# Moving all three layer normalisations of a fused feed-forward and attention kernel to ScalarE

## The chip, the cores and the metric

The kernel runs on one core of one Trainium2 chip. The metric is the device time of one execution in microseconds, as the median of several runs. Times of rows are microseconds from the start of the span unless they are marked ns.

## The reference

The reference is one block with a feed-forward part, attention and the feed-forward part again (B=16 batches of 512 rows, D=256, float32):

```python
x = x + 0.5 * ffn(layernorm(x))
x = x + attention(layernorm(x))        # 16 heads of 16, rotary q and k, exact softmax
x = x + 0.5 * ffn(layernorm(x))
def layernorm(x): return (x - mean(x)) / sqrt(var(x) + 1e-5)    # over the 256 columns
```

The feed-forward part has a dense 256x256 product and an adapter of rank 64. The adapter is chosen for each batch among 8: the one whose small auto-encoder (an encoder to 64, a relu, a decoder) gives the smallest mean squared error on that batch. So a decision stands between the encoder's products and the adapter's. The three normalisations are called 0, 2 and 1 in the code: s=0 feeds the first feed-forward part, s=2 the attention, s=1 the second feed-forward part.

## The kernel before

A batch of 512 rows is 4 tiles of 128 rows by 256 columns. The work of a batch is cut into stages, and each of the five engines has its own order of stages, written out by hand as lists: tensor_order (line 109), scalar_order (598), vector_order (893), gpsimd_order (1234) and a sync order, each with a begin and an end list. `walk` (1394) calls the begin list, the order once for each of batches 1 to 13, and the end list. In an entry `stage("s1", 0, 7, 1)` the second argument is the batch relative to the loop's, so one round of the loop holds attention of batch b, the end of b-1, the first feed-forward part of b+1 and the first normalisation of b+2. An engine runs its list strictly in order and waits on semaphores, so a stage that waits holds up all behind it on its engine.

The stages that matter here:

- `st` on VectorE, `statistics` (2087): four bn_stats (L2092) and four bn_aggr (L2096) of a 128x256 tile, in two halves.
- `rs` on GpSimd, `deviations` (2245): variance plus epsilon (L2248), then the power -0.5 (L2250), for all four tiles at once; for s=1 alone also the offset, mean times that (L2253) and its sign (L2256).
- `lx`, the normalisation, four instructions of 128x256 in two halves. For s=0 and s=2 it is on VectorE, `normalise` (2098), one scalar_tensor_tensor (L2109), subtract and multiply, written to `xn`. For s=1 it is on ScalarE, `normalise` (1938), one activation (L1946) with scale and bias by row.
- `tr` on TensorE (L1745) transposes `xn`. ScalarE copies the result and, for the feed-forward parts, takes sums on the way (L1964 to L1966, L1969). VectorE or GpSimd makes the low part of the split in two (L2118, L2122, L2271).
- `en`, `gr`, `cost`, `pick`, `dn`, `up`: encoder products (L1761, relu on ScalarE L1977), gram products (L1778, L1780) with their reduction on VectorE (L2131), the cost (L1789), the choice (VectorE, then GpSimd L2321 to L2326), the adapter down (L1802) and up with the dense part (L1821, L1822), and the sum on VectorE (L2175).
- `qk`, `va`, `ro1` to `ro3`, `lift`: projections (L1837, L1847), rotation and split in three parts on VectorE, GpSimd and ScalarE, written to DRAM and read back in the layout `stack`.
- `s1` on TensorE (L1680), scores of which VectorE takes the row maxima (L2076), 1024 reductions. `ms` on VectorE (L2082, L2084) splits the maxima in two, `mt` transposes them (TensorE L1729, ScalarE L1936, two DMAs). `s2` computes the scores again with the maxima subtracted (L1692), ScalarE takes the exponential (L1919), 1024 activations, and `pv` multiplies with the values (L1706).
- `nt`, `ot`, `op`: division and transposes of the attention's output (L1868, L1876), the output projection (L1884), and its sum x2 on VectorE (L2222).

Stage mt of heads 4 to 7 waits for more than the maxima: its bank is free only when VectorE has read the half of the output projection from it (`x2_done` of the batch before). VectorE's order there was

```python
    stage("s1", 0, 7, 0)
    stage("lx", +1, 2, 0)
    stage("s1", 0, 7, 1)
    stage("ms", 0, 1)
    stage("op", -1, 0)
    stage("s1", 0, 8, 0)
    stage("lx", +1, 2, 1)
    stage("op", -1, 1)
```

At the very start BEGIN (1383) runs load, st, rs, lx and tr of batch 0. On ScalarE this comes after it has waited for the encoder's weights and cast them (L2018). TensorE's first group (L1895) transposes the decoder's weights.

Of the kernel before, what the change touches and what calls it, by code (L numbers as in the profile page):

```python
# [108 lines left out]
def tensor_order(stage):  # L109
# [27 lines left out]
    stage("gr", +1, 0, 3)
# [15 lines left out]
    stage("nt", -1, 0)  # L153
    stage("nt", -1, 1)
    stage("s2", 0, 1, 0)
    stage("s1", 0, 6, 0)
    stage("up", +1, 0, 0)
    stage("nt", -1, 2)
    stage("s2", 0, 1, 1)
# [3 lines left out]
    stage("s2", 0, 2, 0)  # L163
    stage("ot", -1)
    stage("s1", 0, 7, 0)
# [10 lines left out]
    stage("tr", +1, 2, 0)  # L176
    stage("tr", +1, 2, 1)
    stage("s2", 0, 4, 0)
# [35 lines left out]
    stage("gr", -1, 1, 0)  # L214
    stage("s2", 0, 9, 0)
    stage("tr", +2, 0, 0)
    stage("s1", 0, 14, 0)
    stage("gr", -1, 1, 1)
    stage("s2", 0, 9, 1)
    stage("tr", +2, 0, 1)  # L220
# [11 lines left out]
def tensor_begin(stage):  # L232
# [14 lines left out]
    stage("tr", 1, 0, 1)  # L247
    stage("tr", 0, 2, 0)
    stage("tr", 0, 2, 1)
    stage("en", 1, 0, 0)  # L250
# [17 lines left out]
    stage("dn", 1, 0)  # L268
    stage("s1", 0, 1, 1)
    stage("s1", 0, 2, 0)  # L270
    stage("s1", 0, 2, 1)
    stage("up", 1, 0, 0)
    stage("s1", 0, 3, 0)
    stage("s1", 0, 3, 1)
    stage("up", 1, 0, 1)
    stage("mt", 0, 0)
    stage("s1", 0, 4, 0)
# [9 lines left out]
    stage("s2", 0, 2, 0)  # L287
    stage("s1", 0, 7, 0)
    stage("s2", 0, 2, 1)
    stage("tr", 1, 2, 0)  # L290
    stage("s1", 0, 7, 1)
    stage("s2", 0, 3, 0)
    stage("pv", 0, 0)
    stage("tr", 1, 2, 1)
    stage("mt", 0, 1)
    stage("s1", 0, 8, 0)
    stage("s2", 0, 3, 1)
    stage("s1", 0, 8, 1)
    stage("s2", 0, 4, 0)
    stage("s1", 0, 9, 0)  # L300
    stage("pv", 0, 1)
    stage("s2", 0, 4, 1)
    stage("s1", 0, 9, 1)
    stage("qk", 1, 0)
    stage("s2", 0, 5, 0)
    stage("s1", 0, 10, 0)
    stage("qk", 1, 1)
    stage("s2", 0, 5, 1)
    stage("s1", 0, 10, 1)
    stage("s2", 0, 6, 0)  # L310
    stage("va", 1, 0)
    stage("s1", 0, 11, 0)
    stage("pv", 0, 2)
    stage("s2", 0, 6, 1)
    stage("s1", 0, 11, 1)
    stage("va", 1, 1)
    stage("s2", 0, 7, 0)
    stage("s1", 0, 12, 0)
    stage("qk", 1, 2)
    stage("mt", 0, 2)  # L320
    stage("s2", 0, 7, 1)
    stage("qk", 1, 3)
    stage("s1", 0, 12, 1)
    stage("pv", 0, 3)
    stage("s2", 0, 8, 0)
    stage("s1", 0, 13, 0)
# [2037 lines left out]
```

## Time and profile before

| | us |
|---|---|
| median of 3 runs | 1786.44 (1784.21 to 1788.15) |
| time of the profiled execution | 1784.44 |
| its span, first to last instruction | 1782.6 |
| TensorE busy | 1703.6 (96%) |
| VectorE busy | 1265.2 (71%) |
| ScalarE busy | 973.0 (55%) |
| GpSimd busy | 497.0 (28%) |

A row of a timeline gives start, duration, engine, line, operation, output and inputs with shapes, how many instructions are merged in it, and in brackets the engine's idle time before it with what released it. Matmuls are pipelined, so their durations overlap and starts are a better measure than ends. PE is TensorE, DVE VectorE, ACT ScalarE, POOL GpSimd.

### The profile page before, as it was taken

To read this page: it belongs to the slowest core of one execution; us is meant where nothing else is said; L and a number is where in the kernel's file an instruction comes from. 1 tells how busy PE (TensorE), PEld (TensorE's weight loads), DVE (VectorE), ACT (ScalarE), POOL (GpSimd) and SP (SyncE) were. 2 spreads that over 40 slices of the span, in tenths; PEclk is the share of its full clock that TensorE was granted. 3 is DMA by queue.
4 is the path that set the end of the run, shared out by engine and by line. 5 is a ranking of instruction groups with operands and counts; after the bars stand their busy time and mean duration, and the time that the engine had idled before them with its cause. 6 is when DMAs were issued, how large, how long until landed. Compare 5 with 4: busy or idle time off the path is not lost.

```text
span 1782.6 us, 26353 instructions
## 1 busy us (share of the span) xinstructions
PE 1703.6 (96%) x9064; PEld 997.6 (56%) x9064; DVE 1265.2 (71%) x2829; ACT 973.0 (55%) x1954; POOL 497.0 (28%) x663
## 2 busy tenths in 40 slices
PE   5878999999999999999999999999999999999987
PEld 4624555556565565656556565655656565554345
DVE  6478786867768686776868677686867868576722
ACT  2326474655637465563746556474655647465551
POOL 2314060421406042140604215060421506023010
PEclk9889999999999999999999999999999999999999
DMA  5343342223334222343422234332233434224300
GB/s 133 48 71 72 37 82 32 62 40 60 72 49 79 35 61 42 61 72 48 76 36 62 43 61 72 48 75 36 61 45 60 72 48 75 32 33 70 44 1 24
DMA packets 96715, 99.37 MB, mean 56 GB/s; under 512 B 19972, under 2 KB 88261, under 8 KB 96453
## 3 DMA queue, kind: packets, MB, share of 16 engines
q1 hardware_dynamic: 93830, 97.16, 32.6%
q8 instruction: 72, 1.18, 0.3%
q10 hardware_dynamic: 2752, 0.54, 0.2%
q14 instruction: 61, 0.50, 0.1%
HBM read 63.54 MB, written 33.55 MB: 54 GB/s over the span
## 4 chain that ended last, share of the span: by engine, by line
PE 84%; DVE 8%; ACT 2%; issue 2%; POOL 2%; DMA 1%; SPq 0%; POOLq 0%; ACTq 0%; DVEq 0%
PE ps L1706 11%; PE ps L1692 11%; PE ps L1680 11%; PE ps L1778 10%; PE ps L1761 10%; PE ps L1780 6%; PE ps L1821 5%; PE ps L1837 5%; PE ps L1822 3%; PE ps L1802 3%; PE ps L1745 2%; PE ps L1847 2%; DVE mx L2076 2%; PE ps L1884 2%; PE ps L1868 2%
## 5 line engine op out<-in xcount | busy, mean ns | idle before, releaser
L2076 DVE TENSOR_REDUCE mx<-ps 128x1 f32<-128x512 f32 x1024 | 655.5, 683 | 258.8 <-PE ps L1680 257.6
L1919 ACT ACTIVATE pr<-ps 128x512 f32<-128x512 f32 x1024 | 557.3, 599 | 386.5 <-PE ps L1692 383.0
L1680 PE MATMUL ps<-stack 96*128 96x512 bf16 x1024 | 316.0, 384 | 12.4 <-DVE mx L2076 8.5
L1692 PE MATMUL ps<-stack 98*128 98x512 bf16 x1024 | 314.6, 384 | 9.2 <-ACT pr L1919 3.3
L1706 PE MATMUL ps<-pr,va 128*32 128x512 f32 x2048 | 247.7, 602 | 2.6 <-ACT pr L1919 2.3
L1692 PEld LDWEIGHTS ps<-stack 98*128 98x128 bf16 x1024 | 82.4, 98 | 184.5 <-issue 106.9
L1680 PEld LDWEIGHTS ps<-stack 96*128 96x128 bf16 x1024 | 95.2, 98 | 156.0 <-DVE mx L2076 50.9
L2321 POOL CAST wdh<-wd_all 128x128 fp32r x32 | 9.5, 297 | 585.2 <-DVE adapter L2165 557.4
L2131 DVE SCALAR_TENSOR_TENSOR ps<-ps,wb,h 128x512 f32<-128x512 f32 x128 | 96.5, 755 | 65.1 <-PE ps L1780 65.1
L1780 PE MATMUL ps<-h,gram_w 128*128 128x512 f32 x256 | 130.6, 592 | 0.0
L1706 PEld LDWEIGHTS ps<-pr,va 128*32 128x32 f32 x2048 | 53.7, 109 | 136.2 <-issue 131.2
L1778 PE MATMUL ps<-xh,w_dh 128*128 128x512 f32 x256 | 121.5, 475 | 6.8 <-DVE ps L2131 4.4
L1761 PE MATMUL ps<-xh,w_eh 128*128 128x512 f32 x256 | 123.6, 483 | 0.9 <-DVE xl L2118 0.9
L2248 POOL TENSOR_SCALAR rs<-mv 128x4 f32<-128x4 f32 x48 | 11.4, 237 | 404.7 <-DVE mv L2096 399.6
L1977 ACT ACTIVATE h<-ps,benc 128x512 f32<-128x512 f32 x128 | 87.1, 693 | 64.1 <-PE ps L1761 64.0
L2277 POOL TENSOR_TENSOR qb<-qb,cst 128x512 f32<-128x512 f32 x64 | 91.4, 1428 | 47.4 <-DVE qs L2191 46.9
L1761 PE MATMUL ps<-xl,w_eh 128*128 128x512 f32 x256 | 101.8, 398 | 0.0
L1761 PE MATMUL ps<-xh,w_el 128*128 128x512 f32 x256 | 101.6, 397 | 0.0
L1778 PE MATMUL ps<-xl,w_dh 128*128 128x512 f32 x256 | 101.2, 395 | 0.0
L1778 PE MATMUL ps<-xh,w_dl 128*128 128x512 f32 x256 | 101.1, 395 | 0.0
L2285 POOL TENSOR_TENSOR qb<-qb,parts 128x512 f32<-128x512 f32 x64 | 78.9, 1233 | 79.0 <-ACT parts L1998 79.0
L1821 PE MATMUL ps<-w_bh,xh 128*128 128x256 f32 x256 | 96.4, 376 | 1.5 <-ACT mid L1984 1.5
(153 smaller groups left out, 2951.5 us busy)
## 6 DMA issues: line engine op xcount, KB each, us to landing
stack<-scratch SPq DMA_DIRECT2D x384, 128.0 KB, 6.3
scratch<-parts SPq DMA_DIRECT2D x64, 384.0 KB, 2.6
xin<-in_L_attn_x_dram SPq DMA_DIRECT2D x15, 512.0 KB, 4.0
out_dram<-x SPq DMA_DIRECT2D x15, 512.0 KB, 8.8
stack<-wu_mT SPq DMA_DIRECT2D x128, 4.0 KB, 1.7
cst<-in_const_dram SPq DMA_DIRECT2D x1, 1024.0 KB
raw<-in_L_ffn_W_dec_dram ACTq DMA_DIRECT2D x1, 512.0 KB, 5.6
pr<-in_L_ffn_W_enc_dram SPq DMA_DIRECT2D x2, 256.0 KB, 7.6
```

The costliest lines, as they stand in the source:

```text
L1680: pe.matmul(bank1[:, t % 2, :], stack[0][0:KB, hd, 128 * t:128 * t + 128], stack[1][0:KB, hd, :], start=True, stop=True).then_inc(s1_full. ...
L1692: pe.matmul(bank2[:, a % 2, :], stack[1][:, 4 * g + a, 128 * t:128 * t + 128], stack[0][:, 4 * g + a, :], start=True, stop=True).then_inc( ...
L1706: last = pe.matmul(bank_o[32 * a:32 * a + 32, :], va[b.odd][:, t, 4 * g + a, :], held(b, n)[:, a, :], start=(t == 0), stop=(t == T - 1))
L1761: last = pe.matmul(bank, w[:, c, 2 * p:2 * p + 2, :].rearrange("p n r -> p (n r)"), x[e][:, c, :], start=(c == 0 and w is w_eh and x is xh ...
L1778: pe.matmul(bank, w[:, c, 128 * p:128 * p + 128], x[e][:, c, :], start=(c == 0 and w is w_dh and x is xh), stop=False)
L1780: pe.matmul(bank, gram_w[:, p, :], h[:, p, :], start=False, stop=True).then_inc(gr_full[f].sem, 1)
L1821: pe.matmul(o, x[e][:, c, 128 * t:128 * t + 128], w[:, c, :], start=(c == 0 and n == 0), stop=False)
L1837: last = pe.matmul(bank, y[:, c, 128 * m:128 * m + 128], x[:, c, :], start=(c == 0 and n == 0), stop=(c == C - 1 and n == 2))
L1919: act.activation(held(b, n)[:, a, :], bank2[:, a % 2, :], ACT.Exp, scale=SCALE).then_inc(ex_done.sem, 1)
L2076: dve.tensor_reduce(mx[:, hd // 4 % 2, e:e + 1], bank1[:, t % 2, :], AX.X, ALU.max).then_inc(mx_done.sem, 1)
L2131: dve.scalar_tensor_tensor(out=bank, in0=bank, scalar=wb2[:, p:p + 1], in1=h[:, p, :], op0=ALU.add, op1=ALU.mult, accum_out=r[e][:, p:p + ...
L2277: pool.tensor_tensor(q[:], q[:], v["cos"][:, S * (k // 2):S * (k // 2) + S], ALU.mult).then_inc(cos_done.sem, 1)
```

## The change

VectorE no longer normalises. ScalarE does it for s=0, 1 and 2 with the activation that s=1 had: out = rs * x + shift. GpSimd makes the shift for each of the three, and shift becomes three buffers. Each s has its own semaphore for it, VectorE's statistics wait for the shift of the batch before, and GpSimd for the normalisation of the batch before. The order lists are written anew in places: every `lx` entry of VectorE goes to ScalarE's list, and many neighbours are swapped. The functions:

```diff
@@ scalar @@
             def normalise(b, s, half):
-                if s == 1:
-                    if half == 0:
-                        act.wait_ge(*shifting.at(b, 1))
-                        if initial(b):
-                            act.wait_ge(*tr_full[0].at(b + 1, C - 1))
-                    for t in range(2 * half, 2 * half + 2):
-                        act.activation(xn[1][:, t, 0:D], middle_x(b)[:, t, :], ACT.Identity, bias=shift[:, t, :], scale=rs[1][:, t, :])\
-                           .then_inc(xn_done[1].sem, 1)
+                src, y = (entry(b), middle_x(b), x1[b.third])[s], xn[1 if s == 0 and slot(b, 0) else s]
+                if half == 0:
+                    act.wait_ge(*shifting[s].at(b, 1))
+                    if s == 2:
+                        act.wait_ge(*ot_full.at(b - 2, C - 1))
+                    elif s == 1 and initial(b):
+                        act.wait_ge(*tr_full[0].at(b + 1, C - 1))
+                    elif s == 0 and not slot(b, 0):
+                        act.wait_ge(*tr_full[2].at(b - 1, C - 1))
+                for t in range(2 * half, 2 * half + 2):
+                    act.activation(y[:, t, 0:D], src[:, t, :], ACT.Identity, bias=shift[s][:, t, :], scale=rs[s][:, t, :])\
+                       .then_inc(xn_done[s].sem, 1)
@@ vector, statistics @@
+                dve.wait_ge(*shifting[s].at(b - 1, 1))
@@ vector @@
-            def normalise(b, s, half):
-                if s == 1:
-                    return
...
-                for t in range(2 * half, 2 * half + 2):
-                    dve.scalar_tensor_tensor(out=y[:, t, 0:D], in0=src[:, t, :], scalar=mv[s][:, t, 0:1],
-                                             in1=rs[s][:, t, :].to_broadcast([128, D]), op0=ALU.subtract, op1=ALU.mult)\
-                        .then_inc(xn_done[s].sem, 1)
@@ gpsimd, deviations @@
                 pool.wait_ge(*mv_done[s].at(b, T - 1))
-                pool.sem_inc(passed, 1)
+                pool.wait_ge(*xn_done[s].at(b - 1, T - 1))
...
-                if s == 1:
-                    pool.wait_ge(*rs_done[1].at(b, 0))
-                    pool.tensor_tensor(shift[:], mv[1][:, :, 0:1], rs[1][:], ALU.mult).then_inc(shifting.sem, 1)
...
+                pool.wait_ge(*rs_done[s].at(b, 0))
+                pool.tensor_tensor(shift[s][:], mv[s][:, :, 0:1], rs[s][:], ALU.mult).then_inc(shifting[s].sem, 1)
+                pool.wait_ge(*shifting[s].at(b, 0))
+                pool.sem_inc(passed, 1)
+                pool.tensor_scalar(shift[s][:], shift[s][:], -1.0, None, ALU.mult).then_inc(shifting[s].sem, 1)
```

The entries of the loop that go to ScalarE, and the moves of the lists of which the prediction speaks (the others are of the same kind):

```diff
@@ scalar_order @@
     stage("s2", 0, 2, 1)
+    stage("lx", +1, 2, 0)
     stage("s2", 0, 3, 0)
     stage("mt", 0, 1)
+    stage("lx", +1, 2, 1)
     stage("s2", 0, 3, 1)
+    stage("s2", 0, 4, 0)
     stage("tr", +1, 2, 0)
     stage("tr", +1, 2, 1)
-    stage("s2", 0, 4, 0)
...
+    stage("en", -1, 1, 2)
     stage("qk", +1, 3)
     stage("s2", 0, 8, 0)
-    stage("en", -1, 1, 2)
     stage("en", -1, 1, 3)
+    stage("lx", +2, 0, 0)
+    stage("lx", +2, 0, 1)
     stage("ro2", +1, 2)
     stage("s2", 0, 8, 1)
@@ tensor_order @@
     stage("tr", +1, 2, 0)
+    stage("s2", 0, 4, 0)
     stage("tr", +1, 2, 1)
-    stage("s2", 0, 4, 0)
...
-    stage("pv", 0, 3)
     stage("s1", 0, 13, 0)
     stage("en", -1, 1, 3)
+    stage("pv", 0, 3)
     stage("s2", 0, 8, 1)
@@ tensor_begin @@
     stage("tr", 1, 0, 1)
+    stage("en", 1, 0, 0)
     stage("tr", 0, 2, 0)
     stage("tr", 0, 2, 1)
-    stage("en", 1, 0, 0)
@@ tensor_end @@
     stage("op", -3, 1)
+    stage("s1", -2, 8, 1)
+    stage("s2", -2, 4, 0)
     stage("tr", -1, 2, 0)
     stage("tr", -1, 2, 1)
-    stage("s1", -2, 8, 1)
-    stage("s2", -2, 4, 0)
...
     stage("gr", -2, 1, 1)
+    stage("tr", -1, 1, 0)
     stage("gr", -2, 1, 2)
-    stage("tr", -1, 1, 0)
     stage("tr", -1, 1, 1)
     stage("gr", -2, 1, 3)
+    stage("en", -1, 1, 0)
     stage("cost", -2, 1)
@@ scalar_begin @@
     stage("mt", 0, 0)
+    stage("lx", 1, 2, 0)
     stage("s2", 0, 0, 0)
@@ sync_order @@
+    stage("ro3", +1, 0)
     stage("mt", 0, 2)
-    stage("ro3", +1, 0)
```

## Rows read from the trace of the kernel before

**Rows 1.** The page: TensorE's busy time, and its busy tenths in 40 slices.

```profile
PE 1703.6 (96%) x9064; PEld 997.6 (56%) x9064; DVE 1265.2 (71%) x2829; ACT 973.0 (55%) x1954; POOL 497.0 (28%) x663
...
PE   5878999999999999999999999999999999999987
```

**Rows 2.** Windows: length, busy time of each engine, granted clock, DMA share, GB/s.

```profile
core 0: us, PE busy (x) PEld busy (x) DVE busy (x) ACT busy (x) POOL busy (x), PEclk, DMA share, GB/s
0.00:111.20 111.20, 77.08 (x323) 54.23 (x323) 64.48 (x164) 24.47 (x46) 35.60 (x46) 0.88 0.40 82
111.20:195.60 84.40, 73.45 (x361) 33.37 (x360) 63.96 (x124) 47.90 (x95) 23.36 (x22) 0.96 0.41 63
817.00:921.10 104.10, 103.60 (x566) 61.74 (x565) 77.82 (x174) 60.46 (x123) 30.66 (x41) 1.00 0.33 57
```

**Rows 3.** Waits of TensorE over the span: us in total, times, longest.

```profile
PE ps L1729 <- DVE x L2222: 6.2, 13, 0.7
...
PE ps L1745 <- DVE xn L2109: 4.2, 2, 3.0
```

**Rows 4.** Timeline of batch 7 around the output projection and both normalisations.

```profile
840.95 0.88 DVE L2109 SCALAR_TENSOR_TENSOR xn<-x,mv,rs 128x256 f32<-128x256 f32 x2 [0.50 <-POOL rs L2250]
...
843.46 0.69 DVE L2222 TENSOR_TENSOR x<-ps,x 128x512 f32<-128x512 f32 x1
...
844.21 0.23 PE L1729 MATMUL ps<-mx_id 128*128 128x128 bf16 x1 [0.45 <-DVE x L2222]
...
846.26 0.69 DVE L2222 TENSOR_TENSOR x<-ps,x 128x512 f32<-128x512 f32 x1
...
849.42 1.04 POOL L2250 TENSOR_TENSOR rs<-rs,power 128x4 f32<-128x4 f32 x1
...
851.21 2.08 ACT L1946 ACTIVATE xn<-x,shift,rs 128x256 f32<-128x256 f32 x4 [1.38 <-POOL shift L2256]
```

**Rows 5.** Groups by line on VectorE, ScalarE and GpSimd: count, busy us, mean ns.

```profile
L2109 DVE SCALAR_TENSOR_TENSOR xn<-x,mv,rs 128x256 f32<-128x256 f32 x68 | 29.5, 479 | 8.7 <-POOL rs L2250 8.7
...
L1946 ACT ACTIVATE xn<-x,shift,rs 128x256 f32<-128x256 f32 x60 | 31.3, 590 | 18.5 <-POOL shift L2256 18.5
...
L2256 POOL TENSOR_SCALAR shift<-shift 128x4 f32<-128x4 f32 x16 | 3.9, 247 | 3.1 <-POOL shift L2253 3.1
L2253 POOL TENSOR_TENSOR shift<-mv,rs 128x4 f32<-128x4 f32 x16 | 3.2, 201 | 1.2
```

**Rows 6.** Timeline of the start: ScalarE's cast and the first transposes.

```profile
11.04 1.05 ACT L2018 CAST w_eh<-pr 128x1024 fp32r<-128x1024 f32 x1 [3.41 <-DMA benc<-in_L_ffn_b_enc_dram]
...
12.59 1.91 PE L1745 MATMUL ps<-cst,xn 128*128 128x128 f32 x8
```

**Rows 7.** Timeline of TensorE: the transposes of x1 of batch 0.

```profile
57.59 1.97 PE L1745 MATMUL ps<-cst,xn 128*128 128x128 f32 x8 [3.01 <-DVE xn L2109]
```

**Rows 8.** Timeline of batch 0: normalisations on VectorE and TensorE's waits behind them.

```profile
113.64 1.67 DVE L2109 SCALAR_TENSOR_TENSOR xn<-x,mv,rs 128x256 f32<-128x256 f32 x4 [0.50 <-POOL rs L2250]
...
115.97 1.21 PE L1680 MATMUL ps<-stack 96*128 96x512 bf16 x2 [1.42 <-DVE mx L2076]
...
163.45 0.66 PE L1745 MATMUL ps<-cst,xn 128*128 128x128 f32 x4 [1.19 <-DVE xn L2109]
```

**Rows 9.** Timeline of TensorE in the drain: two waits for VectorE.

```profile
1578.19 1.06 PE L1745 MATMUL ps<-cst,xn 128*128 128x128 f32 x8 [0.87 <-DVE x L2222]
...
1732.25 0.50 PE L1778 MATMUL ps<-xh,w_dh 128*128 128x512 f32 x1 [1.17 <-DVE ps L2131]
```

**Rows 10.** Timeline of batch 7 around the place of the normalisation of batch +2.

```profile
873.35 1.92 PE L1706 MATMUL ps<-pr,va 128*32 128x512 f32 x16
...
875.02 1.04 POOL L2250 TENSOR_TENSOR rs<-rs,power 128x4 f32<-128x4 f32 x1
...
877.30 0.69 ACT L1977 ACTIVATE h<-ps,benc 128x512 f32<-128x512 f32 x1 [2.34 <-PE ps L1761]
...
880.41 0.60 PE L1692 MATMUL ps<-stack 98*128 98x512 bf16 x2
```

More of the change, by code:

```diff
@@ L375, in tensor_end @@
     stage("up", -4, 1, 0)
-    stage("cost", -1, 0)
     stage("s2", -3, 15, 1)
@@ L379, in tensor_end @@
     stage("s2", -2, 0, 0)
+    stage("cost", -1, 0)
     stage("s1", -2, 5, 0)
@@ L473, in tensor_end @@
     stage("s2", -2, 13, 1)
-    stage("dn", -3, 1)
     stage("s1", -1, 2, 1)
@@ L478, in tensor_end @@
     stage("s2", -2, 14, 1)
+    stage("dn", -3, 1)
     stage("s1", -1, 3, 1)
@@ L499, in tensor_end @@
     stage("s2", -1, 1, 1)
+    stage("nt", -2, 3)
     stage("s1", -1, 6, 1)
@@ L610, in scalar_order @@
     stage("s2", -1, 14, 0)
-    stage("pv", -1, 5)
     stage("dn", -2, 1)
@@ L661, in scalar_order @@
     stage("s2", 0, 9, 0)
-    stage("pv", 0, 3)
     stage("ro2", +1, 3)
@@ L666, in scalar_order @@
     stage("tr", +2, 0, 1)
+    stage("pv", 0, 3)
+    stage("ro3", +1, 3)
     stage("s2", 0, 10, 0)
-    stage("ro3", +1, 3)
     stage("s2", 0, 10, 1)
@@ L679, in scalar_begin @@
     stage("dn", 0, 0)
+    stage("lx", 1, 0, 0)
+    stage("lx", 1, 0, 1)
     stage("tr", 1, 0, 0)
     stage("tr", 1, 0, 1)
+    stage("lx", 0, 2, 0)
+    stage("lx", 0, 2, 1)
     stage("tr", 0, 2, 0)
@@ L728, in scalar_begin @@
     stage("mt", 0, 2)
+    stage("s2", 0, 7, 1)
     stage("qk", 1, 3)
-    stage("s2", 0, 7, 1)
+    stage("pv", 0, 3)
     stage("s2", 0, 8, 0)
@@ L819, in scalar_end @@
     stage("mt", -2, 3)
+    stage("pv", -2, 5)
     stage("s2", -2, 12, 0)
@@ L863, in scalar_end @@
     stage("s2", -1, 12, 0)
-    stage("lx", -2, 1, 1)
+    stage("pv", -1, 5)
     stage("s2", -1, 12, 1)
@@ L932, in vector_order @@
     stage("s1", 0, 8, 0)
-    stage("lx", +1, 2, 1)
     stage("op", -1, 1)
@@ L974, in vector_order @@
     stage("s1", 0, 15, 1)
+    stage("cost", -1, 1)
     stage("ms", 0, 3)
-    stage("cost", -1, 1)
 def vector_begin(stage):
@@ L1116, in vector_end @@
     stage("s1", -2, 7, 1)
-    stage("lx", -1, 2, 0)
     stage("ms", -2, 1)
@@ L1185, in vector_end @@
     stage("s1", -1, 8, 0)
+    stage("op", -2, 1)
+    stage("st", -2, 1, 0)
     stage("s1", -1, 8, 1)
@@ L1239, in gpsimd_order @@
     stage("ro2", +1, 1)
-    stage("zs", -1, 1)
     stage("ro1", +1, 2)
@@ L1261, in gpsimd_begin @@
     stage("rs", 0, 2)
-    stage("zs", 1, 0)
     stage("ro1", 0, 0)
@@ L1268, in gpsimd_begin @@
     stage("ro2", 0, 2)
+    stage("ro1", 0, 3)
+    stage("zs", 1, 0)
     stage("pick", 1, 0)
-    stage("ro1", 0, 3)
     stage("ro2", 0, 3)
@@ L1355, in sync_end @@
 def sync_end(stage):
+    stage("mt", -3, 3)
     stage("ro3", -2, 3)
-    stage("mt", -3, 3)
     stage("mt", -2, 0)
@@ L1453, in macaron @@
         stats, mv, rs = ([sb(f"{n}{s}", [128, T, w]) for s in range(3)] for n, w in (("st", 6), ("mv", 2), ("rs", 1)))
-        shift = sb("shift", [128, T, 1])
+        shift = [sb(f"shift{s}", [128, T, 1]) for s in range(3)]
         h = sb("h", [128, NP, S])
@@ L1542, in macaron @@
         eps_done = [sig(f"eps_done{s}", 1) for s in range(3)]
-        shifting = sig("shifting", 2)
+        shifting = [sig(f"shifting{s}", 2) for s in range(3)]
         xn_done = [sig(f"xn_done{s}", T) for s in range(3)]
@@ L2223, in out_project @@
                    .then_inc(x2_done.sem, 1)
-            do = dict(s1=s1, ms=split_maxima, st=statistics, lx=normalise, tl=low_part, gr=gram, cost=cost, pick=choose, up=up, va=values,
+            do = dict(s1=s1, ms=split_maxima, st=statistics, tl=low_part, gr=gram, cost=cost, pick=choose, up=up, va=values,
                            ro1=swap, ro3=low, nt=natural,
```

319 lines of the change are left out of this document (149 added, 170 removed).

## The prediction

> **What bounds the kernel now.** I read the page first. TensorE is busy for 1703.6 of 1782.6 us, 96%, and in the 40 slices only the first four and the last two show less than 9 tenths [rows 1]. Then I cut the span where ScalarE copies the first transposed maxima of a batch (L1936, every fourth of its 64 instructions), and asked for the busy time between cuts. In the middle a batch lasts 104.1 us. Batch 7 has TensorE 103.6 of 104.1 us busy at a granted clock of 1.00, VectorE 77.8, ScalarE 60.5, GpSimd 30.7 [rows 2]. So the middle is TensorE's, to within half a microsecond a batch by that row, and this change takes no matmul away. What it can win are TensorE's waits and the ragged ends: in the first 111.2 us TensorE is busy for only 77.1 and in the next 84.4 for 73.5, with mean clocks of 0.88 and 0.96 [rows 2].
>
> Third, TensorE's waits. One comes once a batch: the transpose of the maxima (L1729) waits for VectorE's L2222, 6.2 us in 13 waits, 0.48 each; two further waits, together 4.2 us, are for VectorE's normalisation itself [rows 3]. Fourth, the timeline of batch 7, to see what stands ahead of L2222. VectorE runs the first half of the normalisation of x1 at 840.95 for 0.88, then reductions and the split maxima, then L2222 at 843.46; TensorE starts L1729 at 844.21 after 0.45 idle. That normalisation sits in VectorE's queue in front of what TensorE waits for [rows 4].
>
> **The change, part by part.** (1) VectorE loses 128 scalar_tensor_tensor of 128x256, 479 ns mean for one [rows 5]; four in a row take 1.67 us [rows 8], so a batch (eight) loses 3.3 us of VectorE.
>
> (2) ScalarE gains as many activations, 590 ns mean [rows 5]; four in a row take 2.08 [rows 4], so 4.2 us a batch: 60.5 becomes 64.7 of 104, 62%. That is hidden as long as an exponential that TensorE needs does not stand behind them; without that cover a group costs up to 2.08.
>
> (3) GpSimd gains, for the first and third normalisation, the product and the sign that the middle one has: 201 and 247 ns [rows 5], and with the gaps it is 0.75 us from the end of the power at 850.46 to the activation at 851.21 [rows 4]. A batch has 1.5 us more on an engine that is busy for 30.7 of 104 [rows 2]; where nothing covers it, each normalisation comes 0.75 us later. The new waits (VectorE's statistics for the shift of the batch before, GpSimd for its normalisation) are for work of a batch ago and cost nothing.
>
> (4) The written orders of all five queues move by a place here and there. In the loop TensorE's fourth encode matmul group now comes before the P·V group, and the stage tr of batch +1 lets s1 and s2 go between. No DMA is added and none moves far; SyncE's moves swap maxima with put, which wait for other things.
>
> **The sum by stage.**
> Start. BEGIN has the normalisation of batch 0. Today the first transposes start at 12.59. On ScalarE the normalisation stands behind the cast of w_eh, which starts at 11.04 and takes 1.05 [rows 6]. So: 12.09 + 2.08 = 14.17, and the transposes start 1.5 later, on the chain that ends last. I take +1.4.
> x1 of batch 0. TensorE waits 3.01 us for VectorE's normalisation until 57.59 [rows 7]. Later by 0.75 and by 2.08 - 1.67 = 0.41: 1.16. The encode that is moved ahead fills the idle but still has to be done either way, so I take +0.8 (0.4 to 1.2).
> Batch 0. The normalisation of 113.64 holds up a reduction, and TensorE waits 1.42 for it; a later one holds up its own transposes by 1.19 [rows 8]. Both leave VectorE; on ScalarE the first stands in front of exponentials, so I count 0.9 of 1.42, and 1.1 of 1.19: -2.0 (-3 to 0).
> Batches 1 to 13. The 0.48 of L1729: with 0.88 us gone from ahead of it, L2222 is bounded by its own matmuls instead, and I count the wait as gone. ScalarE's last hidden layer (877.30, 0.69) comes only just before TensorE's use of it; with the encode ahead of the P·V group of 1.92 that edge goes too, about 0.1 [rows 10]. Together -0.6 a batch, 13 times: -7.8. The bounds are 0 (the next row of VectorE's chain takes it back) and -1.0 (the small waits at L1745 go as well).
> Drain. A wait of 0.87 of the transposes for L2222, with s1 and s2 now put before it, and one of 1.17 between two gram groups, where transposes of the last batch are put in [rows 9]: -0.8 and -0.8. The transposes may themselves be late there, since their normalisation starts only after statistics that follow L2222, so each could be 0.
> Sum: 1.4 + 0.8 - 2.0 - 7.8 - 0.8 - 0.8 = -9.2. The profiled execution took 1784.44 us, its span is 1782.6; so 1775.2 by its own time. The median of the three runs is 2.0 above it, so against the median I forecast 1786.4 - 9.2 = 1777. Its own range, from the bounds above, is about 1772 to 1782. A run of this kernel differs from another by about 0.2%, 3.6 us, which is the least change that counts here.
>
> A rule against it. One normalisation on ScalarE costs 590 ns where VectorE needs 479 [rows 5]. The Trainium skill, page ScalarE: Activation LUTs, section Rules for kernel authors, says to put adds and multiplies on VectorE, the faster of the two for them. The trace agrees on the price of one: 128 x 0.11 = 14 us more engine time in all. If engine time were what decides, the kernel would take 14 us longer; I don't count it, as ScalarE has 39 us of idle a batch and VectorE's queue is what L1729 waits for [rows 2, 4].
>
> **The rivals.**
> *Nothing that can be measured.* From L2222 on, the chain of VectorE is L2222, the statistics of x2, two reductions, the low part, and then the projection of the next batch waits for it. If the relief before L2222 is used up by a wait there, a batch wins 0.1 and not 0.6: -1.3 + 1.4 + 0.8 - 2.0 - 1.6 = -2.7, so 1784. For it: TensorE has no slack beyond 0.5 us a batch in the rows [rows 2]. Against it: the second L2222 at 846.26 starts when its matmuls are through, so that chain should move forward with TensorE. The Trainium skill, Perfetto Trace Analysis, section Identifying the Most-Contended Engine, says that kernels gain in general from work on the engine that is busiest. That is TensorE here and it is left as it is; by that rule the time stays at 1786.
>
> *Slower: ScalarE's queue.* The four activations for batch +2 now stand behind GpSimd's shift and ahead of a cast and of the exponentials of s2(8,1). The power starts at 875.02 and takes 1.04, the shift is ready at 876.8; the hidden-layer activation ends at 877.99 today; from there 2.08 + 0.61 + 1.09 = 881.8, while TensorE starts the next s2 at 880.41 [rows 10]. If the earlier encode does not make up for it, TensorE waits up to 1.4 us a batch. My forecast says it does, since ScalarE is through with the hidden layer up to 1.92 us earlier when the P·V group comes after it [rows 10]. At a wait of 1.0 a batch the sum is 13 x (1.0 - 0.6) + 1.4 + 0.8 - 2.0 - 1.6 = +3.8, so 1790; it decides from about 0.6 a batch.
>
> *More than forecast.* 1.0 a batch, and a first stretch that keeps its full clock since the idle of 1.42 is shorter: 13 x 1.0 = 13.0, -2.0 for batch 0, -1.6 at the end, +2.2 at the start, so -14.4 and 1772; with some microseconds from the clock 1768.
>
> *The change does not do what it says*, as VectorE's relief only turns into idle: that is the first rival by another name; the instructions do move by the diff.
>
> **How the numbers follow.** The forecast (1772 to 1782) has 0.47, more than forecast (below 1772) 0.18, nothing (1783 to 1790, net of noise) 0.20, ScalarE's queue (slower by over 3.6) 0.15. Faster by over 0.2% holds the first two, 0.65; within 0.2% 0.20; slower 0.15. The range leaves out the best tenth of the gains and the worst tenth of the losses: 1767 to 1790. The likeliest case's own range is 1772 to 1782.
>
> **What would show it.** L1946 x192 near 590 ns and no scalar_tensor_tensor of 128x256 on VectorE; L1729's wait for L2222 below 2 us in all; cuts 103.5 us apart in the middle and not 104.1; the first transposes near 14.1; VectorE's busy time lower by some 54 us and ScalarE's higher by some 70. It is wrong if the cuts stay at 104.1 or more, or if TensorE waits on ScalarE's L1919 once a batch for some tenths at s2(9,0); the start is wrong if the transposes still begin at 12.6.

## The result, and the profile after

The changed kernel takes 1781.34 us (median of 8 runs, 1776.97 to 1785.6); the kernel before takes 1785.28 beside it (8 runs, 1783.99 to 1788.49). The ratio is 0.9975, 95% interval 0.9965 to 0.9986: faster by 3.9 us, not by 9.2. The profiled execution took 1781.99 us with a span of 1780.2, 2.4 less than before's.

The page of the kernel after, TensorE's busy time and its slices:

```profile
PE 1710.2 (96%) x9064; PEld 1002.1 (56%) x9064; DVE 1214.3 (68%) x2701; ACT 1038.2 (58%) x2082; POOL 509.3 (29%) x727
...
PE   6778999999999999999999999999999999999987
```

VectorE is busy for 50.9 us less and ScalarE for 65.2 more, so the work has moved as the diff says. The slices look like before's [rows 1]; what changed is below their resolution. So cut the span again at every fourth copy of the transposed maxima (L1936). Windows of the kernel after: length, busy time of TensorE, its weight loads, VectorE, ScalarE and GpSimd, granted clock, DMA share, GB/s.

```profile
0.00:116.80 116.80, 81.70 (x323) 57.25 (x323) 60.05 (x152) 30.52 (x58) 36.15 (x52) 0.88 0.37 78
116.80:202.80 86.00, 77.54 (x360) 35.83 (x361) 58.88 (x113) 52.26 (x104) 24.57 (x26) 0.90 0.39 62
822.00:925.70 103.70, 103.62 (x565) 61.69 (x564) 74.28 (x167) 64.55 (x130) 31.46 (x45) 1.00 0.32 57
1548.90:1646.10 97.20, 93.94 (x507) 49.98 (x504) 70.68 (x152) 57.97 (x115) 28.62 (x36) 1.00 0.33 55
1646.10:1780.20 134.10, 113.33 (x578) 61.55 (x578) 56.37 (x131) 58.56 (x117) 11.59 (x28) 0.99 0.14 25
```

Against the cuts of before (rows 2, and the same cuts for the others) the span's 2.4 us are made up like this:

| stretch | before | after | difference | forecast |
|---|---|---|---|---|
| to the first cut | 111.2 | 116.8 | +5.6 | +2.2 with x1 of batch 0 |
| batch 0 | 84.4 | 86.0 | +1.6 | -2.0 |
| batches 1 to 12 | 1246.5 | 1241.4 | -5.1 | -7.2 |
| batch 13 | 103.0 | 104.7 | +1.7 | -0.6 |
| batch 14 | 100.1 | 97.2 | -2.9 | |
| last stretch | 137.4 | 134.1 | -3.3 | -1.6 with batch 14 |

The middle: the windows of batch 7 leave TensorE 0.08 us idle in 103.70, where before's left 0.5 in 104.1 [rows 2]. The timeline of batch 7, at the place of rows 4:

```profile
846.58 1.09 ACT L1950 ACTIVATE xn<-x,shift,rs 128x256 f32<-128x256 f32 x2
...
848.09 0.69 DVE L2212 TENSOR_TENSOR x<-ps,x 128x512 f32<-128x512 f32 x1 [0.27 <-PE ps L1884]
...
848.83 0.23 PE L1729 MATMUL ps<-mx_id 128*128 128x128 bf16 x1
...
850.88 0.69 DVE L2212 TENSOR_TENSOR x<-ps,x 128x512 f32<-128x512 f32 x1 [0.91 <-PE ps L1884]
```

Before, the first x2 sum stood in VectorE's queue behind other work and TensorE waited 0.45 for it. Now the bracket says that VectorE itself is idle for 0.27 until its matmuls are through, and TensorE's transpose has no bracket: no wait. The normalisation's first half runs on ScalarE meanwhile. The groups by line show what one instruction costs:

```profile
L1950 ACT ACTIVATE xn<-x,shift,rs 128x256 f32<-128x256 f32 x128 | 67.9, 592 | 19.6 <-POOL shift L2245 19.2
L1950 ACT ACTIVATE xn<-xin,shift,rs 128x256 f32<-128x256 f32 x64 | 33.2, 590 | 9.7 <-POOL shift L2245 9.7
...
L2245 POOL TENSOR_SCALAR shift<-shift 128x4 f32<-128x4 f32 x48 | 12.3, 256 | 9.5 <-POOL shift L2242 9.5
```

The start, from the timeline of TensorE in the kernel after:

```profile
14.05 1.97 PE L1745 MATMUL ps<-cst,xn 128*128 128x128 f32 x8 [1.32 <-ACT xn L1950]
...
25.63 0.63 PE L1761 MATMUL ps<-xh,w_el 128*128 128x512 f32 x1
26.06 0.60 PE L1761 MATMUL ps<-xl,w_eh 128*128 128x512 f32 x1
26.48 0.41 PE L1761 MATMUL ps<-xh,w_eh 128*128 128x512 f32 x1
26.73 0.40 PE L1761 MATMUL ps<-xh,w_el 128*128 128x512 f32 x1
...
29.78 0.40 PE L1761 MATMUL ps<-xl,w_eh 128*128 128x512 f32 x1
```

The transposes wait 1.32 for ScalarE and start 1.46 us later than before [rows 6], as forecast. But the last of the 24 first encoder matmuls (L1761) starts at 29.78 and not at 23.93. Look at the distance from one start to the next: 0.43 us up to 26.06 and 0.24 from 26.48. 512 columns in 0.43 us is the level of 1.2 GHz, and from 26.48 it is the level of 2.4, though TensorE worked without a gap from 14.05 on. In before's profile the same matmuls run at 0.24 from the first one, at 18.48. (The granted clock of windows reads 1.00 from 12 to 25 us in both profiles, so the level at the start is read from the distances alone, here and in all that follows.) So 1.46 of the 5.84 us is the normalisation; the other 4.4 is the clock, whose upper level came later in this execution. Whether the change makes it come later is a question for the runs.

Batch 0, from the timeline of the kernel after, where rows 8 had VectorE's normalisation:

```profile
115.76 0.68 DVE L2165 SCALAR_TENSOR_TENSOR x<-ps,x 128x512 f32<-128x512 f32 x1
...
116.48 0.75 DVE L2097 BATCH_NORM_STATS2 st<-x 128x6 f32<-128x256 f32 x2
...
117.84 2.65 DVE L2080 TENSOR_REDUCE mx<-ps 128x1 f32<-128x512 f32 x4
...
118.56 1.20 PE L1680 MATMUL ps<-stack 96*128 96x512 bf16 x2 [1.82 <-DVE mx L2080]
...
174.26 0.88 PE L1692 MATMUL ps<-stack 98*128 98x512 bf16 x2 [1.70 <-ACT pr L1919]
```

The wait for a reduction of the maxima, 1.42 before, is 1.82 now: the sum and the statistics stand in VectorE's queue where the normalisation stood. TensorE's wait of 1.19 for the later normalisation is gone. The 1.70 for an exponential is not its successor: before waited for one there too, at the place of this line:

```profile
168.67 0.88 PE L1692 MATMUL ps<-stack 98*128 98x512 bf16 x2 [1.34 <-ACT pr L1919]
```

By the windows TensorE's idle time in batch 0 has fallen, from 84.40 - 73.45 = 10.95 us [rows 2] to 86.00 - 77.54 = 8.46. What has grown is its busy time, by 4.1 us, at a granted clock of 0.90 and not 0.96.

The drain, from TensorE's timeline of the kernel after, at the place of the second of rows 9:

```profile
1730.65 0.50 PE L1778 MATMUL ps<-xh,w_dh 128*128 128x512 f32 x1 [1.22 <-DVE ps L2121]
...
1734.22 0.66 PE L1745 MATMUL ps<-cst,xn 128*128 128x128 f32 x4 [1.04 <-ACT xn L1950]
```

The wait between two gram groups is 1.22 where it was 1.17, and behind it the transposes that were put in wait 1.04 for the normalisation on ScalarE.

### The profile page after: what moved, and what is told of

Same layout as the page of the kernel before. It is cut to its first block, busy times and chain, and to the rows that moved or that the text cites. A ratio compares the mean times of both kernels' runs of the same rounds, so it can differ in the third digit from the quotient of the medians.

```text
span 1780.2 us, 26545 instructions
## 1 busy us (share of the span) xinstructions
PE 1710.2 (96%) x9064; PEld 1002.1 (56%) x9064; DVE 1214.3 (68%) x2701; ACT 1038.2 (58%) x2082; POOL 509.3 (29%) x727
## 4 chain that ended last, share of the span: by engine, by line
PE 89%; DVE 3%; ACT 3%; issue 2%; DMA 1%; POOL 1%; SPq 0%; POOLq 0%; ACTq 0%; DVEq 0%
PE ps L1706 13%; PE ps L1692 12%; PE ps L1680 12%; PE ps L1761 10%; PE ps L1778 10%; PE ps L1780 6%; PE ps L1821 5%; PE ps L1837 5%; PE ps L1884 3%; PE ps L1822 3%; PE ps L1802 3%; PE ps L1745 2%; PE ps L1847 2%; DVE mx L2080 2%; PE ps L1868 1%
## 5 line engine op out<-in xcount | busy, mean ns | idle before, releaser
L2266 POOL TENSOR_TENSOR qb<-qb,cst 128x512 f32<-128x512 f32 x64 | 98.8, 1544 | 135.3 <-DVE qs L2181 135.3
L1778 PE MATMUL ps<-xh,w_dh 128*128 128x512 f32 x256 | 124.5, 486 | 5.9 <-DVE ps L2121 3.5
L1761 PE MATMUL ps<-xh,w_eh 128*128 128x512 f32 x256 | 122.4, 478 | 3.1 <-DVE xl L2108 3.1
L1981 ACT ACTIVATE h<-ps,benc 128x512 f32<-128x512 f32 x128 | 88.6, 692 | 62.9 <-PE ps L1761 62.8
L1761 PE MATMUL ps<-xh,w_el 128*128 128x512 f32 x256 | 102.8, 402 | 0.0
L1761 PE MATMUL ps<-xl,w_eh 128*128 128x512 f32 x256 | 102.6, 401 | 0.0
L1778 PE MATMUL ps<-xl,w_dh 128*128 128x512 f32 x256 | 101.0, 394 | 0.0
L1778 PE MATMUL ps<-xh,w_dl 128*128 128x512 f32 x256 | 100.9, 394 | 0.0
```

The lines of the kernel that those rows point to most:

```text
L1761: last = pe.matmul(bank, w[:, c, 2 * p:2 * p + 2, :].rearrange("p n r -> p (n r)"), x[e][:, c, :], start=(c == 0 and w is w_eh and x is xh ...
L1778: pe.matmul(bank, w[:, c, 128 * p:128 * p + 128], x[e][:, c, :], start=(c == 0 and w is w_dh and x is xh), stop=False)
L2266: pool.tensor_tensor(q[:], q[:], v["cos"][:, S * (k // 2):S * (k // 2) + S], ALU.mult).then_inc(cos_done.sem, 1)
```

## The experiments

Twelve kernels, five rounds each, in three groups of four; each group ran on one chip beside the kernel before. "Middle" is the time of a batch between cuts in the profile.

### Batch 0's first normalisation back on VectorE

```diff
@@ scalar @@
-            enter(do)
+            enter({name: do[name] for name in do if name != "lx"})
@@ vector @@
-            enter(do)
+            enter(dict(do, lx=normalise_first))
```

`normalise_first` is the old loop of scalar_tensor_tensor for batch 0 alone.

> The changed kernel, with one normalisation back on VectorE: that of batch 0 in BEGIN. In the changed kernel the first transposes start 1.46 us later than before and the last encoder product of batch 0 already 5.84 us later, and the granted clock is full from 26.5 us on instead of 15.5. Theory (the start costs 5.8: the delay of 1.5, and the matmuls behind it at half clock for 4.4 more): the first transposes are back at 12.6, the clock is full from about 15.5, the last encoder product at about 24, and the time falls by 5 to 6 us against the changed kernel, to about 0.994 of the kernel before. Rival (the middle and the end of the kernel wait for something that does not move with the start, so it is given back): the start moves, the time by less than 2 us, ratio about 0.997.

Measured: 1778.29 us (1777.39 to 1779.1), ratio to before 0.996 (0.9944 to 0.9976), span 1775.6. The first transposes start at 12.64, the last of the 24 encoder matmuls at 23.73, and the first cut comes at 112.7. So the late transposes are the normalisation's place on ScalarE. The expected 5 to 6 us below the kernel after are not in the medians. Its interval and that of the kernel after (0.9965 to 0.9986) overlap, so the start's price is in the profile's cuts and not resolved in the medians.

### The same normalisation on ScalarE, but ahead of the cast

```diff
@@ scalar @@
+            enter(dict(lx=normalise))
             act.wait_ge(s_enc, 16 * ENC_LOADS)
             act.copy(w_eh[:], w_e).then_inc(s_high, 1)
-            enter(do)
+            enter({name: do[name] for name in do if name != "lx"})
```

> The changed kernel, with the normalisation of batch 0 still on ScalarE, but ahead of its wait for the encoder weights and their cast. The shift is ready near 10.3, so the normalisation should end near 12.4, and the first transposes should start at 12.6 as before. Theory (what costs is the place in ScalarE's queue, not the engine): same start as with VectorE, full clock from about 15.5, time 5 to 6 us below the changed kernel, ratio about 0.994. Rival (the cast, now behind the normalisation at 12.4 to 13.4, delays the low part of the encoder weights and with it the encoder): the first encoder product comes some 1 us later than 18.5, ratio 0.995 to 0.996.

Measured: 1780.13 us (1778.09 to 1781.22), ratio 0.9971 (0.996 to 0.9982). First transposes at 12.71, the 24th encoder matmul at 23.55. What made them late in the kernel after is not the slower activation but its place behind a cast that waits for a DMA. The early start does not reach the first cut, though: with the upper level from 13.8 us on it still comes at 114.8, 3.6 after before's, at a granted clock of 0.84 in the stretch where before's was 0.88 [rows 2].

### The new order alone, and the move alone

The first keeps before's functions and gives all lists after's order, with VectorE's `lx` entries behind the same neighbours as before. The second is the opposite: after's functions, before's order, with the `lx` entries put into ScalarE's list behind the same neighbours as in after:

```diff
@@ move alone, scalar_order of before @@
     stage("s2", 0, 2, 1)
+    stage("lx", +1, 2, 0)
     stage("s2", 0, 3, 0)
     stage("mt", 0, 1)
+    stage("lx", +1, 2, 1)
...
     stage("en", -1, 1, 3)
+    stage("lx", +2, 0, 0)
+    stage("lx", +2, 0, 1)
     stage("ro2", +1, 2)
```

> The kernel before (both normalisations on VectorE, at their old places among its stages), with the new order of all other stages. It tells the reordering from the move. Theory (in the middle the gain is the 0.45 wait of the maxima's transpose behind a normalisation on VectorE, so the move brings it): the middle batch stays at 104.1 or rises by up to 0.3, the start stays as before, the end gains about 3; time within 3 us of the kernel before, ratio 0.998 to 1.001. Rival (the new order brings the gain by itself): the middle batch at 103.7, ratio about 0.995.

Measured: 1812.58 us (1809.66 to 1816.72), ratio 1.0155 (1.0135 to 1.0176), middle 106.1. Waits of TensorE over the span of this kernel:

```profile
PE ps L1745 <- DVE xn L2109: 13.2, 13, 1.0
...
PE ps L1729 <- DVE x L2222: 6.2, 13, 0.7
```

Neither expectation had a middle above 104.4. The old wait is there untouched, and a new one of 1.0 a batch beside it: in the new order the transposes of x1 come before VectorE has normalised it. Of the 2.0 us that a batch is longer this is one half, and a wait of 0.3 of a gram group (L1778) for its reduction is a further part; the rest is not traced. Its window of batch 0 is needed below:

```profile
114.70:198.30 83.60, 76.91 (x360) 34.56 (x361) 61.82 (x121) 48.16 (x96) 23.90 (x22) 0.90 0.39 64
```

> The changed kernel's division of work, with the old order of all stages but the moved normalisations, which stand on ScalarE behind the same stages as in the changed kernel. Theory (the move alone frees the maxima's transpose): middle batch near 103.7, the late start of the changed kernel (last encoder product of batch 0 near 29.8), and the end as before, so about 1784, ratio 0.998 to 1.001. Rival (without the reordering ScalarE's exponentials are late behind the normalisations): middle batch at 104.1 or more and a wait of TensorE for L1919 of some tenths in each, ratio 1.002 to 1.006.

Measured: 1799.02 us (1791.05 to 1800.29), ratio 1.007 (1.0049 to 1.0091), middle 104.48. L1729 waits no more, but the timeline of one batch shows this:

```profile
886.08 0.69 ACT L1981 ACTIVATE h<-ps,benc 128x512 f32<-128x512 f32 x1 [2.34 <-PE ps L1761]
...
886.66 2.07 ACT L1950 ACTIVATE xn<-xin,shift,rs 128x256 f32<-128x256 f32 x4
...
888.63 0.61 ACT L2002 CAST parts<-qb 128x512 bf16<-128x512 f32 x1
...
889.14 1.07 ACT L1919 ACTIVATE pr<-ps 128x512 f32<-128x512 f32 x2
...
889.79 0.87 PE L1692 MATMUL ps<-stack 98*128 98x512 bf16 x2 [0.44 <-ACT pr L1919]
```

Read it from above: the hidden layer, four normalisations of s=0, a cast, and only then the exponential that frees a bank for s2. By the distances of its matmuls' starts TensorE loses 0.60 + 0.27 = 0.87 us there, in each batch. That is the mechanism of the rival "ScalarE's queue", at the place and with the instructions that it named. Batch 0 took 91.4 us instead of 84.4:

```profile
111.20:202.60 91.40, 80.50 (x362) 35.15 (x361) 60.32 (x116) 52.05 (x104) 24.28 (x26) 0.87 0.38 59
```

TensorE's idle time in it is 10.90 us, as in before's 10.95 [rows 2]; the 7.0 us are busy time at a granted clock of 0.87 instead of 0.96. Whether the change brings the lower level is not shown.

### One swap, alone and undone

```diff
@@ tensor_order of the move alone; the other run undoes the same in after @@
-    stage("pv", 0, 3)
     stage("s1", 0, 13, 0)
     stage("en", -1, 1, 3)
+    stage("pv", 0, 3)
```

> The normalisations moved with the order of before (1799.0, a batch of 104.5 us in the middle, 0.87 us of it TensorE's waits for exponentials at s2(9,0)), plus one single move: TensorE's fourth encoder group now ahead of the P.V group. Theory (the late exponentials come from the hidden layer's activation, which waits for that group; up to 1.92 us earlier it is through in time): the 0.87 goes, the middle falls to 103.6 to 103.8 a batch, and the time by 12 x 0.8 = 9.6 to 1789. Rival (ScalarE is late there by the four normalisations themselves, 2.08 us): the middle stays at 104.3 to 104.5, and the time at 1797 to 1799.

Measured: 1799.88 us (1796.24 to 1803.05), ratio 1.0078 (1.0058 to 1.0098), middle 104.79: no better than without the swap. The waits of its TensorE say why:

```profile
PE ps L1761 <- ACT h L1981: 15.1, 13, 1.2
```

The earlier encoder group has to wait until ScalarE is through with the hidden layer of the group ahead of it, and in before's ScalarE order that activation stands behind a projection's and two exponentials. The 0.87 is gone, and 1.2 a batch has come in its place. My theory of a single swap was wrong. By this wait TensorE's swap needs ScalarE's (L1981's entry `en`, -1, 1, 2 ahead of `qk` and `s2`), which after's order has; no run has these two alone.

> The kernel after with that one move undone: P.V ahead of the fourth encoder group, all else as in after. By the theory (that move is what keeps the middle at TensorE's floor) the wait for the exponentials comes back, a batch goes from 103.7 to about 104.5, and the time from 1781 to 1791. Rival (the other moves carry the gain, for instance the transposes of batch +2 behind s2(9,0)): 103.7 to 103.9 a batch, 1781 to 1784.

Measured: 1787.53 us (1783.77 to 1792.55), ratio 1.0006 (0.9991 to 1.0022), middle 104.21, between the two expectations. The exponential is late again at the same place, but by less: TensorE loses about 0.4 there by the distances. That ScalarE's list and the transposes of batch +2 are already placed for it is the likely reason, and not tested by itself. So this one swap is worth 0.51 a batch within the new order and nothing outside of it.

### Which of the two normalisations pays

Before's order again, with s=2 alone on ScalarE, then with s=0 alone (batches 1 and up):

```diff
@@ s=2 alone, against the move alone; scalar, normalise @@
+                if s == 0:
+                    return
@@ scalar_order @@
-    stage("lx", +2, 0, 0)
-    stage("lx", +2, 0, 1)
@@ vector_order, at before's place @@
+    stage("lx", +2, 0, 0)
+    stage("lx", +2, 0, 1)
```

> Before's order, with only the normalisation s=2 moved to ScalarE (at the place it has there in after); s=0 stays on VectorE at its place of before, so also at the start and for batch +2. Theory: the 0.45 of L1729 is s=2's alone, since it is what stands in VectorE's queue ahead of L2222, and the exponentials' wait is s=0's alone: a batch is 103.6 to 103.7, twelve times 0.4 us below before, the start is as before, and the time is 1785 - 5 = 1780. If batch 0 suffers from s=2 as it does with both moved (91.4 for 84.4 us), 1784 to 1787. Rival (each normalisation on ScalarE delays exponentials somewhere): 104.1 or more a batch, 1786 to 1790.

Measured: 1780.76 us (1776.63 to 1784.16), ratio 0.9977 (0.9964 to 0.999). The window of a batch in its middle:

```profile
816.10:919.70 103.60, 103.53 (x566) 61.70 (x564) 76.41 (x170) 62.57 (x127) 31.57 (x45) 1.00 0.34 57
```

> Before's order, with only the normalisation s=0 of batches 1 and up on ScalarE (the place it has there in after); s=2, and batch 0 at the start, stay on VectorE. Theory (the two moves act by themselves: s=2 takes away 0.48 a batch, s=0 adds the exponentials' wait of 0.87): both moved gave 104.48, so this gives 104.09 + 0.87 = 104.96 a batch in the middle, L1729's wait for VectorE's second x2 sum stays at 0.45 to 0.48, and the time is 1785 + 12 x 0.87 = 1795. Rival (they share a chain, and the one wait hides the other): 104.5 or less a batch, 1787 to 1790.

Measured: 1798.47 us (1797.26 to 1805.93), ratio 1.0092 (1.0075 to 1.011). Waits of its TensorE over the span:

```profile
PE ps L1692 <- ACT pr L1919: 8.2, 19, 0.7
PE ps L1729 <- DVE x L2229: 5.6, 13, 0.6
```

The middles, all in before's order:

| | s=0 on VectorE | s=0 on ScalarE |
|---|---|---|
| s=2 on VectorE | 104.09 | 104.87 |
| s=2 on ScalarE | 103.61 | 104.48 |

Down a column the batch falls by 0.48 and 0.39, along a row it rises by 0.78 and 0.87. The two moves act nearly by themselves. s=2 carries the whole gain, since it stood ahead of the x2 sum. s=0 takes nothing off TensorE's path and puts 2.08 us in front of exponentials; the new order spends its swaps on hiding that, and ends at 103.70, 0.09 above what s=2 alone gives with the lists as they were. In the medians the two are alike, 0.9975 and 0.9977 of before. The total of s=0 alone missed by 3.5 us (1795 expected). In its profile the middle gives less than expected, but batch 0 took 85.6 us, 1.2 more than before's, and the last stretch 139.4, 2.0 more and with more of it at the lower clock level (table below).

### Batch 0, the drain, and a version of both

s=2 alone, with batch 0's s=2 on VectorE too; then the same with the five end lists of after, nothing else changed:

```diff
@@ scalar_begin @@
-    stage("lx", 0, 2, 0)
-    stage("lx", 0, 2, 1)
@@ vector_begin @@
     stage("st", 0, 2, 1)
+    stage("lx", 0, 2, 0)
+    stage("lx", 0, 2, 1)
@@ second run: tensor_end, scalar_end, vector_end, gpsimd_end, sync_end as in the kernel after @@
```

> Before's order, with only s=2 of batches 1 and up moved to ScalarE; batch 0's s=2 stays on VectorE too. With s=2 of batch 0 on ScalarE TensorE waited 4.0 us for it in batch 0 and that batch took 87.05 us instead of before's 84.4. Theory: batch 0 is back at 84.4, the middle stays at 103.61, so the span is 1778.0 - 2.6 = 1775.4 and the time 1777 to 1778. Rival (batch 0 is bound by something else in that stretch, or the clock takes it back): 86 to 87 us for batch 0, no gain over 1780.

Measured: 1781.43 us (1779.86 to 1786.24), ratio 0.9982 (0.997 to 0.9995). Batch 0 is back at 84.25 us, as expected; the median is not lower, which is not. And the reason that I gave for batch 0 was wrong: TensorE's wait for the normalisation of its s=2 (4.05 us with s=2 alone on ScalarE, 2.63 here) lies near 60 us, ahead of the first cut. In the stretch of batch 0 itself what fell is a wait for which the profile names no cause, from 2.28 to 1.56 us, and time at the lower level; how they hang on the move is open. The profiled execution (span 1784.3) shows where a gain of this size can go. Its TensorE:

```profile
12.47 1.91 PE L1745 MATMUL ps<-cst,xn 128*128 128x128 f32 x8
...
21.11 0.77 PE L1761 MATMUL ps<-xh,w_eh 128*128 128x512 f32 x1
21.68 0.63 PE L1761 MATMUL ps<-xh,w_el 128*128 128x512 f32 x1
...
26.35 0.40 PE L1761 MATMUL ps<-xh,w_eh 128*128 128x512 f32 x1
...
28.92 0.40 PE L1761 MATMUL ps<-xl,w_eh 128*128 128x512 f32 x1
```

The transposes are early, and the 24th encoder matmul is 5.0 us late all the same, as the clock's upper level comes only at 26.3. The first cut is at 115.3, 4.1 above before's. Up to there this kernel has the division and the order of before, but for GpSimd's shifts, so next to nothing of the change is in these 4.1 us. The next run has the same program as this one up to the end lists, the upper level from 13.7 us and its first cut at 109.6: 5.7 us between two executions of one start.

> The same as the run before it, with the end lists of all five queues as in after. From the last cut but two to the end (batches 14 and 15's tail) after took 97.1 + 134.1 us where before's order takes 100.2 + 137.5, but 104.7 instead of 102.4 for the one ahead. Theory (the gain of the drain is the order's, not the division's): 3.1 + 3.4 - 2.3 = 4.2 us less than the run before it, 1773 to 1774. Rival (the drain's gain hangs on the order of after's loop ahead of it): no more than 1 us less.

Measured: 1777.0 us (1774.78 to 1779.22), ratio 0.9962 (0.9949 to 0.9974). Against the run ahead of it the stretch from batch 13's cut to the end is 340.0 instead of 344.3 us, and the medians differ by 4.4. The expected size (4.2) is there, but the clock has a hand in it (and in the spans, 1784.3 and 1774.8, the start's 5.7). Batches 13 and 14 give 1.1 of it (102.7 + 100.7 to 104.8 + 97.6). For the last stretch, all profiles together, sorted by how long the granted clock was at its lower level in it (its last 5 us left out):

| lower level for (us) | end lists of before | end lists of after |
|---|---|---|
| 3.4 | | 134.1 (three runs) |
| 6.8 | 137.4 (three) | 135.5 |
| 10.2 | 139.4 | 136.5 |
| 13.7 | 139.9 | 137.7, 137.7, 137.9 |
| 17.1 | 140.9 | |

Across a row the lists differ: 1.9 to 2.9 us. Down a column the time at the lower level differs, and the stretch grows by some 0.35 us for each us of it. So I estimate that of after's 3.3 us in that stretch 1.9 are the order's and 1.4 the clock's. Each figure is one profile, and the kernels of a column differ ahead of the stretch.

> The kernel after once more, on the same chip as the three ahead of it. The median should be 1779 to 1783, with the middle at 103.7 a batch. For the start: two profiles with this very begin of the program had the full clock from 26.5 and 25.4 us. If it is fixed by the program, it is there again and the last of the first 24 encoder matmuls starts at 29.3 to 29.8; if it moves from execution to execution, anywhere from 25.4 on (17 to 18 us for the clock was seen in two kernels that are the same up to 30 us).

Measured: 1778.21 us (1776.83 to 1782.16), ratio 0.9968 (0.9955 to 0.998). The combined version is faster than before by an interval that ends at 0.9974. Against the kernel after on the same chip it is 1.2 us lower with overlapping ranges, so it is not shown to be better, only as good with s=0 left where it was. In the profile of after again the clock's upper level came at 26.8.

### Is it the gap that keeps the clock down?

```diff
@@ tensor @@
             last.then_inc(s_wt, 1)
+            for _ in range(7):
+                pe.transpose(ps[:, 4, 0:128], ident, ident)
             enter(do)
```

> The kernel after, with seven more transposes of the identity on TensorE, into a bank that nothing reads, in the gap before the first transposes of batch 0 (it waits there for the normalisation on ScalarE). The outputs are unchanged. In the trace of after the first transposes start 1.46 us later than before, but the last of the 24 first encoder matmuls 5.84 us later, and the granted clock is full from 26.5 instead of 15.5 us. Theory (the idle engine keeps its clock low): with TensorE busy in the gap the clock is full before 20 us, the last encoder matmul starts near 25.4 instead of 29.8, and the run is some 2 to 4 us below after (1781), at 1777 to 1779. Rival (the clock's rise has nothing to do with that gap): full clock at 26 us as in after, no difference.

Measured: 1779.03 us (1776.88 to 1782.53), ratio 0.9961 (0.9946 to 0.9976). The transposes start at 14.04 as in after, the upper level comes at 16.2 and the 24th encoder matmul at 24.95: the theory's numbers in the profile. But one profile is one draw. Here are all starts, the upper level by the distances of the matmuls, each from one profiled execution; within a row TensorE has the same instructions there:

| first transposes | upper level from (us) |
|---|---|
| near 12.6 (before and seven runs) | 13.7, 13.8, 14.1, 15.0, 15.2, 15.5, 23.5, 26.3 |
| near 14.1 (after, after again, and the three other runs with its start) | 17.1, 18.1, 25.4, 26.5, 26.8 |
| 14.04 with filler | 16.2 |

Both unfilled rows have late ones, up to 26.3 and 26.8. The early start has two of eight, the late start three of five. That leans to the gap's making it more likely and shows no more; the filler's one draw can't settle it. The span of the filled kernel (1780.5) was no lower than after's; its last stretch had 13.7 us at the lower level where after's had 3.4.

## Why the prediction was right or wrong

Faster, inside the range and by the main mechanism, but with 3.9 us instead of 9.2, and with several terms of the wrong size or sign. That the total lies inside, at 1781.3 of 1772 to 1782, owes something to luck: in the profile the drain with batch 13 gave 2.3 us more than forecast, partly by the clock, and the start and batch 0 together 7.0 less, in large part by the clock. The range itself is narrower than its terms: their bounds add up to -15.8 and +2.6, so 1771 to 1789.

**The wait for the x2 sum** (forecast: gone). It is gone: the list of after's waits has none of L1729 for that sum. And it is worth 0.48 a batch: that is the step from 104.09 to 103.61 when s=2 alone moves. The hidden layer's edge of 0.1 did not appear; instead 0.09 is lost against s=2 alone. So a batch gained 0.39 in the middle (5.1 / 12 = 0.43 in the mean of batches 1 to 12) and not 0.6. That takes 2.1 of the forecast's 7.2 for batches 1 to 12.

**Batch 13.** The -7.8 counted it as one of thirteen equal batches. It grew by 1.7. The combined version shows that this is the end lists' doing: it has 104.8 there, and 102.7 with before's end lists. The same lists give it back, and more, one batch later.

**ScalarE's queue** (forecast: the earlier encoder group makes up for it). The rival's mechanism exists, 0.87 a batch in the move alone, within its bound of 1.4 and above its point of decision of 0.6. That the order hides it was right. That the encoder's swap does it was only half of the step: alone it costs 1.2 where it saves 0.87, and of the kernels run it pays only inside the new order, where ScalarE's entries are moved along.

**The start** (forecast +1.4). The transposes are 1.46 later, for the reason given. The cut is 5.6 later. So the term was right for the transposes. What it is worth at the cut is not resolved: two executions of one start, with the upper level from 13.7 and 26.3, have their cuts at 109.6 and 115.3; the move alone, with the same late transposes and the upper level from 18.1, has its cut at 111.2, as before; and after's order with early transposes and the upper level from 13.8 has it at 114.8. So the clock has a large part in the profile's +5.6, and whether any of the 1.46 is in it is open.

**x1 of batch 0** (forecast +0.8). In the move alone these transposes start at 58.87, 1.28 after before's 57.59 [rows 7], just past the bound of 1.2, and by the 12th projection matmul 0.35 is left, though the clock helps there: before's first three of these are 0.43 us apart and the move's 0.24. In after an encoder group runs ahead of them, and what is left can't be read apart from the clock.

**Batch 0** (forecast -2.0, measured +1.6). The failed step is "Both leave VectorE", that is, that leaving pays here. The 1.42 became 1.82, and in the new order alone, with VectorE normalising, it is 1.46: the move did not lower it. The 1.19 is gone, but in the new order alone it is gone too. That run has batch 0 in 83.6 us with 6.69 of them idle on TensorE; after, at the same granted clock of 0.90, has 86.0 with 8.46 idle. So there the move costs 2.4 us, and the waits that it adds are mostly exponentials', 2.7 us in all against 0.4: ScalarE's queue, which the forecast had priced at 0.5 and 0.1. The order took more idle time out than the move put back, 10.95 in before against 8.46, and this gain of 2.5 comes near the forecast by another road. The stretch is longer all the same, as the busy time grew by 4.1: 17.1 us were at the lower level against 6.8. Whether the change brings that is not shown.

**Drain** (forecast -1.6, with batch 13's share -2.2; measured, batch 13 counted in, -4.5). The 0.87 of the transposes [rows 9] is gone. The 1.17 between two gram groups is not, as the rows show, so that term of -0.8 failed. The gain is the order's for the greater part: 1.2 in batches 13 and 14 and by my estimate 1.9 in the last stretch, 3.1 in all, and 1.4 of the clock. I had priced two waits where the lists were rewritten throughout.

**The rule on adds and multiplies.** The activation costs 592 ns where VectorE's instruction cost 479 [rows 5], and still s=2 gains by moving. For s=0 the table sides with the Trainium skill (ScalarE: Activation LUTs, Rules for kernel authors): left on VectorE it costs TensorE nothing, moved it costs 0.78 to 0.87 a batch until the order is rewritten. What decides in both is whose queue TensorE waits for at that place.

## What to carry to other kernels

Move work off a queue only where the timeline shows it ahead of something that the bound engine waits for; test each moved piece by itself, as one of them may carry the gain while another is paid for with new waits. A stage that is moved may need its neighbours' order on the other engines changed with it: s=0 did, while s=2 gained as much in the old order as both do in the new. The order alone and the move alone were both slower here, by 1.55% and 0.7%, and together they gained 0.25%. Before a term is read off a stretch with idle in it, compare the distance of like matmuls there, or a draw of the clock is taken for an effect of the change.

## What the runs showed of the hardware

The same program, with TensorE at work without a wait from 11 us until the level rose, had its upper clock level from 13.7 us in one execution and from 26.3 in another (the two runs with s=2 alone moved and batch 0's left on VectorE, whose lists differ only in the end). The Trainium skill, TensorE: Matmul & The Clock Gate, section What's actually happening, says that the number of matmuls at the lower level differs from run to run of one kernel, and that the ramp costs under 1% of a typical kernel's span; the 4.1 us of the first cut are 0.23% of the span, so it agrees, but it is as much as this change is worth, 0.25%. The lower level came back in the drain too, for 3.4 us in after's profile and up to 13.7 in others with the same end lists, and the last stretch took 134.1 and 137.7 to 137.9 us with them.
